# The guard of the squared q and k norms moves from a VectorE maximum to a ScalarE rectifier and a Newton operand

## What was changed

The maximum is taken out of `norms`, so a sum goes to ScalarE as it is. ScalarE forms `rn = Relu(ss - 1e-24)` and then `Ln(2^20 * rn + 2^20 * 1e-24)`, which is the logarithm of the guarded sum, and the Exp as before. The Newton step takes the maximum with 1e-24 in the place of an addition of 0.0. The biases are two columns that GpSimd fills once.

```diff
-def newton_step(dve, y, x, eps, product, done, first):
+def newton_step(dve, y, x, eps, product, done, first, guard=ALU.add):
     dve.tensor_tensor(product, y, y, ALU.mult).then_inc(done, 1)
     dve.wait_ge(done, first + 1)
-    dve.scalar_tensor_tensor(product, x, eps, product, ALU.add, ALU.mult).then_inc(done, 1)
+    dve.scalar_tensor_tensor(product, x, eps, product, guard, ALU.mult).then_inc(done, 1)
...
             def unit_scale(u):
-                act.wait_ge(sem("q_guarded"), u + 1)
-                act.wait_ge(sem("k_guarded"), u + 1)
+                act.wait_ge(sem("q_summed"), u + 1)
+                act.wait_ge(sem("k_summed"), u + 1)
+                if u == 0:
+                    act.wait_ge(sem("floor"), 1)
...
-                act.activation(rn[:, u % 2, :], ss[:, u % 2, :], ACT.Ln, scale=float(2 ** 20)).then_inc(sem("ln"), 1)
+                act.activation(rn[:, u % 2, :], ss[:, u % 2, :], ACT.Relu,
+                               bias=floor[:, 0:1]).then_inc(sem("over_floor"), 1)
+                act.wait_ge(sem("over_floor"), u + 1)
+                act.activation(rn[:, u % 2, :], rn[:, u % 2, :], ACT.Ln, scale=float(2 ** 20),
+                               bias=floor[:, 1:2]).then_inc(sem("ln"), 1)
...
         def gpsimd(pool):
+            pool.memset(floor[:, 0:1], -1e-24)
+            pool.memset(floor[:, 1:2], 1e-24 * 2 ** 20).then_inc(sem("floor"), 1)
...
             def norms(u, kind):
...
                 dve.tensor_reduce(at, sq[:, kind, :].rearrange("p (h d) -> p h d", h=8), AX.X, ALU.add).then_inc(summed, 1)
-                dve.wait_ge(summed, u + 1)
-                dve.tensor_scalar(at, at, 1e-24, None, ALU.max).then_inc(guarded, 1)

             def refine(u):
...
-                newton_step(dve, rn[:, u % 2, :], ss[:, u % 2, :], 0.0, rn_step[:, :], sem("refined"), REFINED * u)
+                newton_step(dve, rn[:, u % 2, :], ss[:, u % 2, :], 1e-24, rn_step[:, :], sem("refined"), REFINED * u,
+                            ALU.max)
```

More of the change, by code:

```diff
@@ L605, in local_stack @@
         rn_step = st.sb("rn_step", [P, 16])
+        floor = st.sb("floor", [P, 2])
         hn = st.sb("hn", [P, P])
@@ L1041, in norms @@
             def norms(u, kind):
-                summed, guarded = (sem(("q_", "k_")[kind] + name) for name in ("summed", "guarded"))
+                summed = sem(("q_", "k_")[kind] + "summed")
                 at = ss[:, u % 2, 8 * kind:8 * kind + 8]
```

## The computation

```python
def l2norm(t):
    return t / jnp.maximum(jnp.linalg.norm(t, axis=-1, keepdims=True), 1e-12)

def attn_layer(x, Wqkv, qs, ksc, Wo):
    q, k, v = jnp.split(x @ Wqkv, 3, -1)      # then cut into heads
    q = l2norm(q) * qs
    k = l2norm(k) * ksc
    ...                                        # rotary factors, windowed softmax, output product
```

## Where the time went without the edit

| what | value |
| --- | --- |
| median of the runs | 634.49 us |
| span of the profiled execution (slowest core) | 633.2 us |
| VectorE busy over the span | 441.0 us (70%) |
| ScalarE busy over the span | 303.3 us (48%) |
| GpSimd busy over the span | 191.1 us (30%) |
| VectorE busy from 205 to 490 us, inside level 2 | 231.94 of 285.00 us |
| ScalarE busy in the same stretch | 173.63 us |
| TensorE busy in the same stretch, mean granted clock | 251.46 us, 0.96 of full speed |

### One profiled run, no edit

How to read it: one execution, slowest core, us unless ns; L and a number is a source line. 1 busy time by engine, 2 the same in 40 slices (tenths; PEclk the granted TensorE clock), 3 DMA queues, 4 the chain that set the end, 5 groups by cost and what they waited for, 6 DMA issues and landing times. The chain is left out here.

```text
span 633.2 us, 14742 instructions; the slowest of 8 cores (621.6 to 633.2 us)
## 1 busy us (share of the span) xinstructions
PE 497.2 (79%) x5794; PEld 343.4 (54%) x5794; DVE 441.0 (70%) x964; ACT 303.3 (48%) x627; POOL 191.1 (30%) x180
## 2 busy tenths in 40 slices
PE   4795477877535798898898898989989756699996
PEld 3694254655421556556566564565555542367774
DVE  3756557866464476988988979878879636856773
ACT  3442222543522355655666566666676432353432
POOL 1440313212002432614424325235244105602230
PEclk9998668978967588999999999999999876799998
DMA  8803400000034500151133024015011007057700
GB/s 237 265 7 69 163 2 18 1 9 18 2 53 147 184 23 16 27 183 34 26 124 93 15 67 163 15 27 201 4 26 28 9 1 199 21 196 229 220 2 8
DMA packets 29267, 49.58 MB, mean 78 GB/s; under 512 B 4752, under 2 KB 22032, under 8 KB 28304
## 3 DMA queue, kind: packets, MB, share of 16 engines
q1 hardware_dynamic: 28928, 48.52, 25.3%
q10 hardware_dynamic: 272, 0.13, 0.1%
HBM read 35.82 MB, written 6.42 MB: 67 GB/s over the span
## 5 line engine op out<-in xcount | busy, mean ns | idle before, releaser
L965 POOL TENSOR_TENSOR s_cs<-s_cs,s_sn 128x512 f32<-128x512 f32 x56 | 70.5, 1268 | 197.9 <-DVE s_sn L1037 197.9
L687 PE MATMUL psum<-s_wqkv,s_ya 128*128 128x512 f32 x168 | 95.1, 664 | 30.1 <-DMA s_wqkv<-in_l_wqkv 16.1
L974 POOL TENSOR_TENSOR s_qn<-s_cs,s_rn 128x512 f32<-128x512 f32 x52 | 54.6, 1051 | 47.6 <-DVE s_rn L1056 47.5
L869 ACT ACTIVATE s_sq<-psum 128x512 f32<-128x512 f32 x56 | 33.3, 595 | 57.4 <-PE psum L687 57.0
L687 PEld LDWEIGHTS psum<-s_wqkv,s_ya 128*128 128x128 f32 x168 | 27.7, 203 | 59.7 <-DVE s_sn L1037 35.1
L1033 DVE TENSOR_TENSOR s_cs<-psum,s_tab 128x512 f32<-128x512 f32 x56 | 38.4, 686 | 20.9 <-ACT s_sq L869 20.7
L677 PE MATMUL psum<-pack_first,s_qn 128*128 128x128 f32 x224 | 39.4, 304 | 11.8 <-DVE s_qn L974 6.5
L919 ACT ACTIVATE s_va<-psum 64x256 f32<-64x256 f32 x96 | 36.3, 378 | 12.6 <-PE psum L687 11.6
L951 ACT ACT_TABLE_LOAD x32 | 41.1, 1283 | 0.6
L1048 DVE TENSOR_REDUCE s_ss<-s_sq 128x8 f32<-128x512 f32 x56 | 37.9, 677 | 0.7 <-ACT s_sq L869 0.4
L1037 DVE TENSOR_TENSOR s_sn<-psum,s_tab 128x512 f32<-128x512 f32 x56 | 38.0, 678 | 0.0
(11 more groups left out here) (395 smaller groups left out, 1216.0 us busy)
## 6 DMA issues: line engine op xcount, KB each, us to landing
s_wqkv<-in_l_wqkv SPq DMA_DIRECT2D x6, 1536.0 KB, 8.9
rel_d<-s_raw SPq DMA_DIRECT2D x8, 768.0 KB, 4.0
s_vb<-s_va SPq DMA_DIRECT2D x72, 65.0 KB, 2.0
s_rel<-rel_d SPq DMA_DIRECT2D x8, 512.0 KB, 5.2
s_w<-in_l_w SPq DMA_DIRECT2D x8, 384.0 KB, 8.5
s_wo<-in_l_wo SPq DMA_DIRECT2D x6, 512.0 KB, 8.6
s_expert_weights<-in_l_wg SPq DMA_DIRECT2D x8, 192.0 KB, 5.7
s_expert_weights<-in_l_wu SPq DMA_DIRECT2D x8, 192.0 KB, 5.7
```

Source lines behind the costliest of these rows:

```text
L687: pe.matmul(wide_bank(kind, u), ya[:, tile(s)], wqkv[:, (s // 2) % 2, cols(i * U + g, BANK)], start=True, stop=True).then_inc(sem(done), 1)
L869: act.activation(sq[:, kind, :], wide_bank(("q", "k")[kind], u), ACT.Square).then_inc(sem(("q_squared", "k_squared")[kind]), 1)
L965: engine.tensor_tensor(cs[:, kind, u % 3, :], cs[:, kind, u % 3, :], sn[:, kind, u % 2, :], ALU.add).then_inc(sem(("q_sum", "k_sum")[kind] ...
L974: engine.tensor_tensor(qn[:, kind, u % 2, :].rearrange("p (h d) -> p h d", h=8), cs[:, kind, u % 3, :].rearrange("p (h d) -> p h d", h=8), ...
```

## Measured

The kernel now needs 3.2% less time.

The kernel takes 613.01 us in the median of four runs (612.23 to 615.67), against 634.42 us before: a ratio of 0.9675, 95% interval 0.9644 to 0.9705.

What follows compares the result with a forecast made beforehand. The prediction took level 2 to be bound by a chain running mostly through VectorE. Twelve stages at 0.75 us gave 9 us and level 1 about 0.5 more, so 625 us from 634.42, range 615 to 633.

Steps and rivals of the forecast that it cites:

- The guard is long because of GpSimd: VectorE in level 2: the guard, 601 ns, takes far more than it needs alone, being long when GpSimd works.
- The first two guards of a stage: Level 2 stage: about 0.2 us each counts, as the second sum could not start ahead of a ScalarE square.
- The third guard: Level 2 stage, 336.17: it stands in a full VectorE queue ahead of a rotation, so its 0.52 us counts whole.
- The last guard: Level 2 stage, 339.73: Ln waits for it, so 0.42 us counts, less about 0.25 for the new rectifier.
- So a stage gains 1.1 us: Level 2: 0.2 + 0.2 + 0.52 + 0.42 - 0.25, about 1.1 us a stage, counted as 0.75.
- The discount: Level 2 stage: 1.1 us counted as 0.75, part being lost where GpSimd's products and additions hold the end.
- Level 1 gives 0.5 us: The four units of level 1: about 0.5 us gained beyond level 2's 9 us.
- The other side: All 28 units: guards fill VectorE waits, rectifier adds 0.25 us each, 4 us not covered: 638.5 us; slower 0.06.

## Afterwards

### Why the forecast had the direction right and the size wrong

The main cause of the 21 us: on VectorE the guard (the maximum with 1e-24) waited for GpSimd, and most of that wait was on the path. A guard that met no operation of GpSimd took 170 to 173 ns; the 328 of 448 that met one ended 24 to 34 ns after it, 741 ns long in the median. With the guard left on VectorE, but as a reduction, none of which took over 172 ns, the kernel took 615.54 us, against 613.01 with the change and 634.42 before. With ScalarE's part of the change added and VectorE's guard kept, it took 643.05 us.

The forecast fell short in two terms. In the mean of the eight cores' spans the change gave 19.1 us: 13.3 in level 2, where 9 were forecast, and 5.8 in level 1, where 0.5 were. The steps one by one, for a stage of level 2, in which two units, a and b, have two guards each; one such stage was read in both kernels:

- *The guard is long because of GpSimd, and VectorE's queue is the path in level 2.* Right, by the runs just told.
- *The first two guards of a stage give 0.4 us, since the second sum waits for a square on ScalarE.* This step failed. The square that the forecast had read there is that of q of unit b. It holds up the rotation that follows the sums, not the second sum. Without the guards the two sums run one after the other, and the rotation starts 0.93 us earlier, held only by that square.
- *The third guard counts whole, 0.52 us.* It does not. In the stage that was read, 0.20 us was left of it: the sum ahead of it now starts 2.05 us behind the rotation of q of unit b, in place of 1.71, as it sits idle 0.26 us until the square of k of unit b is done.
- *The last guard gives 0.42 us less 0.25 for the rectifier, ScalarE's new operation.* The rectifier was sized too small: with the longer Ln behind it, it costs 0.43 us, as the kernel without it has stages 0.42 to 0.43 us shorter, and the kernel that has it beside the old guard has them 0.44 us longer than before the change. That it counts for unit b alone, as was said, fits: it is one such length in a stage. It takes 306 ns, not the 216 ns that Ln took, and Ln itself grew to 308 ns. The Trainium skill, page "ScalarE: Activation LUTs", section "What ACT_TABLE_LOAD costs", states that each operand given as a column adds about 93 ns to an operation of ScalarE; 216 to 308 ns agrees. In the stage that was read the last guard and the rectifier about cancel (0.03 us).
- *So a stage gains 1.1 us, of which 0.75 is counted, as GpSimd's string takes back a part.* The sum of 1.1 was near the 1.16 us measured in that stage, but by luck, as the errors of its terms cancel: 0.93 + 0.20 + 0.03 in place of 0.4 + 0.52 + 0.17. The discount failed: it had no row behind it, and the 1.16 us gained up to the refinement came out whole at the end of the stage. GpSimd had room: after the change it still sits idle 1.09 us ahead of a product of unit b, waiting for VectorE's refinement. Level 2 gave 13.3 us in the mean of the cores, not the 9 of twelve stages at 0.75.
- *Level 1 gives 0.5 us.* This term had no row behind it, and it is the largest miss against its size. With the change in level 2 alone the kernel took 617.83 us, 4.8 more than with all of it (5.8 in the mean of the cores' spans). In the one stage of level 1 that can be compared at the full clock throughout, the gain is 1.0 us (22.44 to 21.44 us from one addition to the stream to the next). Where TensorE's granted clock fell to its lower level there, 1.2 GHz, the same stage took 24 to 26.5 us before, and in the profiled execution after the change it fell on no core. In the median over the cores this one stage takes 25.46 us with the change in level 2 alone and 21.45 with all of it, so some 3 of its 4 us go with the clock. Why the clock stayed up is not shown. It fell on 15 of 16 cores where TensorE had waited 1.29 us for VectorE just before, and on 1 of 16 where it had waited 0.60; but it also fell on only 3 of 8 cores in the kernel that keeps the maximum on VectorE and has the rectifier too.
- *The other side: the guards fill time in which VectorE would wait, and the rectifier lengthens the chain, 638.5 us.* The second half is real, 0.43 us in each stage of level 2. The first holds for the smaller part: of the 2.25 us of the four guards in the stage that was read, 1.58 come back where the rectifier is left out too.

### What to carry to other kernels

When small operations of one engine have a length several times that of their shortest, see what runs beside them: if they end with another engine's operation, the length is a wait, and another form of the same operation may not have it. Before a wait is put into a sum, make sure which of several alike tasks the row belongs to (here the squares of two units and of q and k share one line). And a discount needs a row of its own, as every other term does.

### What the runs showed that was not expected

A reduction over pairs, 128x8 out of 128x16, took 169 to 172 ns under GpSimd's work, where the maximum in place, 128x8, took up to 1145 ns. The Newton operation that now has the maximum in the place of an addition kept its 174 ns, so the guard there is free. In level 1, near 130 us, the granted clock stayed at 2.4 GHz on all cores where it had fallen to 1.2 GHz for 3.4 to 10.2 us on 7 of 8, and over all six kernels it fell the more often the longer TensorE had waited for VectorE just ahead of it: on 15 of 16 cores after 1.29 us, on 6 of 8 after 1.03, on 3 of 8 after 0.86 and on 1 of 16 after 0.60.
